# Two of layer 0's four near tiles in three fp32r passes, split through the PSUM bank ps0

**Profiler page.** One profiled execution on the slowest core, in us unless ns is written; L12 is line 12 of the kernel. 1 busy time (PEld: TensorE's weight loads), 2 busy tenths in 40 slices (PEclk: granted clock), 3 DMA queues, 4 the chain that ended last, 5 costly groups with the idle time before them and its releaser, 6 DMA issues.

```text
span 889.5 us, 13353 instructions
## 1 busy us (share of the span) xinstructions
PE 854.1 (96%) x3482; PEld 648.2 (73%) x3482; DVE 749.0 (84%) x2296; ACT 658.0 (74%) x2200; POOL 721.7 (81%) x452
## 2 busy tenths in 40 slices
PE   0699999999999999999999999999999999999998
PEld 0267777777777777777777777777777777777874
DVE  0457898898988999888998989888989889899883
ACT  2187778777877788777878778777888778777752
POOL 6779988988888888888888888888887767777770
DMA  8770632016330442206330253305411063300000
GB/s 186 158 160 4 154 74 60 15 23 138 71 72 3 98 96 42 68 4 157 70 72 3 49 111 72 72 4 124 98 41 36 11 143 69 69 1 1 1 1 0
DMA packets 41521, 58.51 MB, mean 66 GB/s; under 512 B 22148, under 2 KB 29668, under 8 KB 37349
## 3 DMA queue, kind: packets, MB, share of 16 engines
q1 hardware_dynamic: 36869, 55.07, 27.1%
q0 software_dynamic: 4096, 2.11, 1.9%
q10 hardware_dynamic: 480, 0.49, 0.2%
HBM read 54.49 MB, written 3.15 MB: 65 GB/s over the span
## 4 chain that ended last, share of the span: by engine, by line
PE 94%; POOL 2%; DMA 1%; ACT 1%; issue 1%; DVE 0%; ACTq 0%; SPq 0%
PE vec_sums L671 13%; PE vec_sums L672 13%; PE vec_sums L673 13%; PE act_sums L671 13%; PE act_sums L673 13%; PE act_sums L672 13%; PE ps L661 12%; POOL emb L248 2%; PE ps L665 1%; PE vec_sums L775 1%; DMA x_shift<-x_rows 1%; ACT scaled L415 0%; PE ps L654 0%; DMA emb<-table,ids_sb 0%; DMA bases_sb<-bases 0%
## 5 line engine op out<-in xcount | busy, mean ns | idle before, releaser
L415 ACT ACTIVATE scaled<-act_sums,xs 128x128 f32<-128x128 f32 x2048 | 585.0, 369 | 170.8 <-PE act_sums L673 170.1
L587 DVE SCALAR_TENSOR_TENSOR cur<-vec_sums,xs,cur 128x128 f32<-128x128 f32 x1920 | 522.7, 341 | 38.3 <-PE vec_sums L673 36.7
L260 POOL TENSOR_TENSOR scaled<-scaled 128x1024 f32<-128x1024 f32 x192 | 461.0, 2401 | 96.1 <-ACT scaled L415 90.5
L671 PE MATMUL vec_sums<-w_lo,cur_hi 128*128 128x512 f32 x512 | 251.2, 491 | 0.3 <-DVE cur L587 0.3
L671 PE MATMUL act_sums<-w_lo,cur_hi 128*128 128x512 f32 x512 | 201.5, 394 | 2.9 <-DVE cur_lo L534 1.5
L672 PE MATMUL vec_sums<-w_hi,cur_hi 128*128 128x512 f32 x512 | 200.3, 391 | 0.0
L673 PE MATMUL vec_sums<-w_hi,cur_lo 128*128 128x512 f32 x512 | 200.1, 391 | 0.0
L673 PE MATMUL act_sums<-w_hi,cur_lo 128*128 128x512 f32 x512 | 199.8, 390 | 0.0
L672 PE MATMUL act_sums<-w_hi,cur_hi 128*128 128x512 f32 x512 | 199.5, 390 | 0.0
L248 POOL DMA_INDIRECT emb<-table,ids_sb x128 | 122.9, 960 | 34.7 <-issue 25.3
L661 PE MATMUL ps<-z,w 128*128 128x512 f32 x256 | 130.4, 592 | 2.0 <-DVE z L521 2.0
(11 more groups left out here) (69 smaller groups left out, 310.7 us busy)
## 6 DMA issues: line engine op xcount, KB each, us to landing
x_shift<-x_rows SPq DMA_DIRECT2D x128, 256.0 KB, 5.0
x_four<-x_rows SPq DMA_DIRECT2D x124, 64.0 KB, 2.0
x_shift<-x_rows SPq DMA_DIRECT2D x93, 64.0 KB, 5.2
x_rows<-xt SPq DMA_DIRECT2D x21, 128.0 KB, 2.2
emb<-table,ids_sb POOLq DMA_INDIRECT x128, 2.5
scaled<-w SPq DMA_DIRECT2D x4, 512.0 KB, 6.6
wt<-W_top SPq DMA_DIRECT2D x2, 512.0 KB, 6.0
x_rows<-xt SPq DMA_DIRECT2D x3, 96.0 KB, 2.1
```

The costliest lines, as they stand in the source:

```text
L260: nc.gpsimd.tensor_tensor(total, total, halves[:, n], ALU.add).then_inc(part_added, 1)
L415: last = nc.scalar.activation(scaled[:, p % 2, q, e % 2, i * MAPS:(i + 1) * MAPS], act_sums[:, j % ACT_BANKS, i * MAPS:(i + 1) * MAPS], AC ...
L587: nc.vector.scalar_tensor_tensor(out=cur1[:, c % 2, e, :], in0=vec_sums[:, unit % VEC_BANKS, i * MAPS:(i + 1) * MAPS], scalar=factor(c, QU ...
L671: nc.tensor.matmul(bank, hi, w1_lo[:, maps], start=True, stop=False)
```

**Starting point.**

| | before |
|---|---|
| median time | 891.41 us (three runs, 891.36 to 891.62) |
| profiled execution, its time | 891.34 us |
| its span in the trace | 889.5 us |
| TensorE (PE) busy | 854.1 us, 96% |
| VectorE (DVE) busy | 749.0 us, 84% |
| ScalarE (ACT) busy | 658.0 us, 74% |
| GpSimd (POOL) busy | 721.7 us, 81% |
| granted TensorE clock | 1.0 |

**Computes.**

```python
def _cin_forward(inputs, filters):       # inputs: 512 x 32 fields x 32 dims
    x0 = inputs
    prev = inputs
    outs = []
    for W in filters:                    # 32*32 -> 128 maps, then 32*128 -> 128 maps
        z = jnp.einsum('bhd,bmd->bhmd', x0, prev)
        b, h, m, d = z.shape
        z = z.reshape(b, h * m, d)
        cur = jnp.einsum('bpd,pn->bnd', z, W[0])
        cur = jax.nn.relu(cur)
        prev = cur
        outs.append(cur)
    return jnp.sum(jnp.concatenate(outs, axis=1), axis=-1)

z = _cin_forward(e, (filter_0, filter_1))          # e: the gathered embeddings
h = jnp.concatenate([z.reshape(z.shape[0], -1), dense_ctx], axis=1)
h = jnp.maximum(h @ W_top1 + b_top1, 0.0)
h = jnp.maximum(h @ W_top2 + b_top2, 0.0)
y = h @ W_top3
```

**Change tried.** Two of the four near tiles of strips 3 to 31 are made in three fp32r passes. VectorE writes the product of such a tile into `ps0`, ScalarE casts it to `z_hi`, VectorE writes the rest to `z_lo`; the second tile follows through the same bank. The far product of these strips goes through `ps0` too. VectorE's products of a strip are spread from m = 7 of one step to m = 2 of the next, and the tiles' slots on TensorE, the casts' slots on ScalarE and the transposes' bank and slot move. The output layers' `h1` and `h2` lie in `x_shift`.

```diff
-PIECES = 3
+PIECES = 4
+WHOLE = 2
+SPLIT = ST - WHOLE
+PLAIN_STRIPS = 3
...
-TILE_SLOTS = (7, 8, 10, 11)
+TILE_SLOTS = (9, 10, 11, 12)
+SPLIT_HIGH_SLOTS = (3, 7)
 FAR_SLOT = 13
-TURN_SLOT = 3
+TURN_SLOT = 9
...
-FAR_HIGH_SLOT = 7
+FAR_HIGH_SLOT = 1
+PLAIN_FAR_HIGH_SLOT = 7
-FOUR_SLOT = 11
+FOUR_SLOT = 12
...
-        far_whole = z[0:3 * FIELDS, FAR, :]
+        def far_whole(a):
+            return z[0:FAR_ROWS, FAR, :] if a < PLAIN_STRIPS else ps0[0:FAR_ROWS]
...
 ScalarE
+            def split_high(a, t):
+                act.wait_ge(l0_done, a)
+                act.wait_ge(z_ready, PIECES * a + 3 + t)
+                nc.scalar.copy(z_hi[:, t], ps0[:]).then_inc(z_hi_ready, 1)
...
+                    if slot in SPLIT_HIGH_SLOTS and PLAIN_STRIPS <= a + 2 < STRIPS:
+                        split_high(a + 2, SPLIT_HIGH_SLOTS.index(slot))
...
 VectorE, product(a, piece)
+                    nc.vector.tensor_tensor(z[:, near], x_shift[:, s, near],
+                                            ps_four[:].unsqueeze(1).to_broadcast([P, WHOLE, COLS]),
+                                            ALU.mult).then_inc(z_ready, 1)
+                elif piece == 1:
+                    if a >= PLAIN_STRIPS:
+                        dve.wait_ge(acc0_done, a)
+                    nc.vector.tensor_tensor(far_whole(a), x_shift[0:FAR_ROWS, s, FAR], ps_four[0:FAR_ROWS],
                                             ALU.mult).then_inc(z_ready, 1)
                 else:
+                    t = 1 + WHOLE + piece - 2
+                    if a >= PLAIN_STRIPS:
+                        if piece == 2:
+                            dve.wait_ge(far_ready, a + 1)
+                        else:
+                            dve.wait_ge(z_lo_ready, SPLIT * (a - PLAIN_STRIPS) + 1)
+                    nc.vector.tensor_tensor(z[:, t] if a < PLAIN_STRIPS else ps0[:], x_shift[:, s, t], ps_four[:],
                                             ALU.mult).then_inc(z_ready, 1)
+
+            def split_low(a, t):
+                dve.wait_ge(z_hi_ready, SPLIT * (a - PLAIN_STRIPS) + t + 1)
+                nc.vector.scalar_tensor_tensor(out=z_lo[:, t], in0=ps0[:], scalar=1.0, in1=z_hi[:, t].bitcast(F32),
+                                               op0=ALU.mult, op1=ALU.subtract).then_inc(z_lo_ready, 1)
...
 VectorE, step(a), after the chain operations of m
-                    if a + 2 < STRIPS:
+                    if a + 2 < PLAIN_STRIPS:
                         if m < PIECES:
                             product(a + 2, m)
                         if m == 4:
                             far_low(a + 2)
+                    elif a + 2 < STRIPS:
+                        if m == 0:
+                            far_low(a + 2)
+                            product(a + 2, 2)
+                        if m == 1:
+                            split_low(a + 2, 0)
+                        if m == 2:
+                            product(a + 2, 3)
+                        if m == 3:
+                            split_low(a + 2, 1)
+                    if a + 2 < STRIPS:
                         if m == 6:
                             take_cur0(a + 2)
                             add(acc0, acc0_done, a + 2, ps0[:])
+                    if m == 7 and PLAIN_STRIPS <= a + 3 < STRIPS:
+                        product(a + 3, 0)
+                        product(a + 3, 1)
...
 TensorE
             def layer1(a, t):
-                pe.wait_ge(z_ready, PIECES * a + (1, 1, 3, 3)[t])
+                if a >= PLAIN_STRIPS:
+                    if t == 0:
+                        pe.wait_ge(z_lo_ready, SPLIT * (a - PLAIN_STRIPS + 1))
...
-                nc.tensor.matmul(ps0[:], w0[:, t, :], z[:, 1 + t, :], start=(t == 0), stop=False)
+                if a < PLAIN_STRIPS or t < WHOLE:
+                    nc.tensor.matmul(ps0[:], w0[:, t, :], z[:, 1 + t, :], start=(t == 0), stop=False)
+                else:
+                    n = t - WHOLE
+                    nc.tensor.matmul(ps0[:], w0_lo[:, n], z_hi[:, n], start=False, stop=False)
+                    nc.tensor.matmul(ps0[:], w0_hi[:, n], z_hi[:, n], start=False, stop=False)
+                    nc.tensor.matmul(ps0[:], w0_hi[:, n], z_lo[:, n], start=False, stop=False)
```

More of the change, by code:

```diff
@@ L126, in build_cin_tower @@
         z = sb("z", [P, 1 + ST, COLS])
+        z_hi = sb("z_hi", [P, SPLIT, COLS], F32R)
+        z_lo = sb("z_lo", [P, SPLIT, COLS], F32R)
+        w0_hi = sb("w0_hi", [P, SPLIT, MAPS], F32R)
+        w0_lo = sb("w0_lo", [P, SPLIT, MAPS], F32R)
         far = sb("far", [3 * FIELDS, COLS], F32R)
@@ L144, in build_cin_tower @@
         bt2 = sb("bt2", [P, M2])
-        h1 = sb("h1", [P, M1, B])
-        h2 = sb("h2", [P, M2, B])
+        h1 = x_shift[:, 0, 1:1 + M1]
+        h2 = x_shift[:, 1, 1:1 + M2]
         y_sb = sb("y_sb", [1, B])
@@ L185, in build_cin_tower @@
         z_ready = sem("z_ready")
+        w0_split_high = sem("w0_split_high")
+        w0_split = sem("w0_split")
+        z_hi_ready = sem("z_hi_ready")
+        z_lo_ready = sem("z_lo_ready")
         far_hi_ready = sem("far_hi_ready")
@@ L219, in ahead, with far_high_slot @@
             return min(UNITS, unit + 1 + min(LEAD, FIRST_LEAD + (unit + 1) // LEAD_STEP))
+        def far_high_slot(a):
+            if a < 0:
+                return FIRST_FAR_HIGH_SLOT
+            return FAR_HIGH_SLOT if a + 2 >= PLAIN_STRIPS else PLAIN_FAR_HIGH_SLOT
         def place(unit):
@@ L233, in turned_in @@
         def turned_in(a):
-            t, k = divmod(a + PER_TILE - 1, PER_TILE)
+            t, k = divmod(a + PER_TILE, PER_TILE)
             return t if k == 0 and 0 < t < TILES else None
         def turn_bank(first, last):
-            return act_sums[:, 0] if (first, last) == (0, 1) else ps0[:]
+            return act_sums[:, 0] if (first, last) == (0, 1) else ps0[:] if first else ps_four[:]
         block = ctx.enter_context(nc.Block())
@@ L358, in _ @@
             for a in range(2, STRIPS):
-                turn = turned_in(a - 3)
+                turn = turned_in(a - 4)
                 if turn is not None:
@@ L421, in copy_four @@
                 s = a % 2
+                if turned_in(a - 3) is not None:
+                    act.wait_ge(x_copied, turned_in(a - 3) + 2)
                 act.wait_ge(four_in[s], (a // 2 + 1) * FOUR_DMAS * DMA)
@@ L431, in far_high @@
                 act.wait_ge(z_ready, PIECES * a + 2)
-                nc.scalar.copy(far[:], far_whole).then_inc(far_hi_ready, 1)
+                nc.scalar.copy(far[:], far_whole(a)).then_inc(far_hi_ready, 1)
+            def split_high(a, t):
+                act.wait_ge(l0_done, a)
+                act.wait_ge(z_ready, PIECES * a + 3 + t)
+                nc.scalar.copy(z_hi[:, t], ps0[:]).then_inc(z_hi_ready, 1)
             def step(a):
@@ L441, in step @@
                         take_xs((a + 2) // PER_TILE, XS_SLOTS.index(slot))
-                    if slot == TURN_SLOT and turn is not None:
+                    if slot == TURN_SLOT + 1 and turn is not None:
                         copy_x(turn)
-                    if slot == (FAR_HIGH_SLOT if a >= 0 else FIRST_FAR_HIGH_SLOT) and a + 2 < STRIPS:
+                    if slot == far_high_slot(a) and a + 2 < STRIPS:
                         far_high(a + 2)
+                    if slot in SPLIT_HIGH_SLOTS and PLAIN_STRIPS <= a + 2 < STRIPS:
+                        split_high(a + 2, SPLIT_HIGH_SLOTS.index(slot))
                     if a == -1 and slot == FIRST_FOUR_SLOT:
@@ L458, in _ @@
             nc.scalar.copy(w0_far[:], w0_far_raw[:]).then_inc(w0_high, 1)
+            act.wait_ge(w0_ready, 2)
+            nc.scalar.copy(w0_hi[:], w0[:, WHOLE:ST]).then_inc(w0_split_high, 1)
             for i in range(W1_PARTS):
@@ L504, in _ @@
         def _(dve):
-            near = [slice(1, 1 + ST // 2), slice(1 + ST // 2, 1 + ST)]
+            near = slice(1, 1 + WHOLE)
             def product(a, piece):
@@ L515, in product @@
                         dve.wait_ge(far_ready, a)
-                if piece == 1:
-                    nc.vector.tensor_tensor(z[0:FAR_ROWS, FAR], x_shift[0:FAR_ROWS, s, FAR], ps_four[0:FAR_ROWS],
+                    nc.vector.tensor_tensor(z[:, near], x_shift[:, s, near],
[5 more added lines that the diff above has]
+                    nc.vector.tensor_tensor(far_whole(a), x_shift[0:FAR_ROWS, s, FAR], ps_four[0:FAR_ROWS],
                                             ALU.mult).then_inc(z_ready, 1)
                 else:
-                    tiles = near[piece // 2]
-                    nc.vector.tensor_tensor(z[:, tiles], x_shift[:, s, tiles],
-                                            ps_four[:].unsqueeze(1).to_broadcast([P, ST // 2, COLS]),
+                    t = 1 + WHOLE + piece - 2
[5 more added lines that the diff above has]
+                    nc.vector.tensor_tensor(z[:, t] if a < PLAIN_STRIPS else ps0[:], x_shift[:, s, t], ps_four[:],
                                             ALU.mult).then_inc(z_ready, 1)
```

(36 more changed lines are left out.)

**Predicted.** A ring of waits through ps0 (26.7 us, against some 25.2 us of TensorE work) was taken to lengthen each step by 1.15 us; over 29 steps 33 us, so 891.4 + 33 = 925 us, range 906 to 936.

**Effect.** Slower: a run takes 5.3% more time than it did.

The changed kernel takes 938.67 us (median of four, 937.96 to 938.90) where the kernel before takes 891.38 us beside it. The ratio is 1.053, with a 95% interval of 1.0512 to 1.0548: 47.3 us slower. The forecast was slower, 925 us, with a range that ended at 936.

The account below looks back on a forecast made before the run.

Parts of the forecast that it names:

- the ring: Loop of waits through ps0: layer 0's first tile, far tile, ScalarE's cast, VectorE's work, next strip's first tile; 26.7 us.
- TensorE stands still about 1.5 us a step before slot 9: Layer 0's first tile waits there for VectorE's second split, so each step grows by 1.15 us.
- The ring takes 26.7 us: Sum of 8.85 us on TensorE, 1.48 through ScalarE's cast, 16.3 on VectorE and 0.1 for the last hand-over.
- TensorE's part: First tile to end of far tile: 11.93 us before, less 2.7 for two slots and 0.35 for two tiles, 8.85.
- VectorE's part: VectorE's work without a pause, from its read of ps0 through the splits: 16.3 us, plus 0.1 for the last hand-over.
- The step before takes 25.56 us: One step of 16 slots on TensorE in the kernel before repeats every 25.56 us (405.61 to 431.17).
- Three passes take about 10 us from TensorE: Two layer 0 tiles in each of 29 strips take about 0.69 us instead of 0.86, saving about 10 us.
- VectorE's total work rises by about 1 us a step and still fits: VectorE's whole work in a step grows by about 1 us and still fits in the step.
- The waits of ScalarE for the new products look short: ScalarE's waits for the products that VectorE now writes were expected to be short; no size given.
- The strongest way to the other side: Shorter VectorE operations on ps0 or an earlier cast: ring below 25.2 us, TensorE dense, 881 us; chance of faster 0.13.

**Why the prediction was right in direction and too small.**

The kernel became 47.3 us slower (891.4 to 938.7 us, ratio 1.053, interval 1.0512 to 1.0548). The main cause is the order of VectorE's work in a step. Between its read of a strip's sums in the bank `ps0` and the second split of the next strip it now runs 16.7 us without a pause. TensorE waits for the end of that run (for the split, before the first tile of layer 0) and for banks of `vec_sums` that are released inside it. The step of 25.69 us became 27.32, and 29 x 1.63 = 47.3. With the far product and its split moved out of that run the kernel took 896.1 us, although VectorE did the same operations. The direction and the ring were forecast; its length was not, and the measured time lies above the range.

- *A ring of waits through `ps0` binds (first tile, far tile, ScalarE's cast, VectorE's run, first tile of the next strip), and TensorE stands still about 1.5 us a step before slot 9, where layer 0's first tile waits for the second split.* The ring was right, the place of the waiting was not. Moving a 0.3 to 0.8 us add from VectorE's idle time into the run, with no work added, made the kernel 16.7 us slower; doing the add twice, with the second one outside the run, cost 1.0 us for 49.9 us of added work. The wait before slot 9 was 0.4 us: most of TensorE's idle time came earlier, 24.9 us in all on banks of `vec_sums`. The banks form a second ring of nearly the same length, which the prediction did not have. With the two split products in SBUF and the first tile no longer waiting for the second split, the kernel still took 918.3 us, a step of 26.63.
- *The ring takes 26.7 us.* This is the step that failed: it took 27.31. Both parts were sized too short.
  - TensorE's part, first tile to the end of the far tile, is 9.08 us and not 8.85. The forecast put the first tile down at 0.86 us, its length in a dense stream. Behind a wait it takes 1.13 us, since the 0.16 us that it would share with the pass ahead of it are gone and it takes 0.1 us longer itself.
  - VectorE's part is 16.76 us with the last hand-over and not 16.4. The far split, the product behind it and the chain operation behind that each start only when the one ahead of them has ended (446.55, 447.27 and 448.00), where VectorE's other hand-overs here overlap by about 0.1 us. That makes 2.18, 0.72 and 0.73 us of what was put down as 2.07, 0.60 and 0.60. Only the product has a wait in the program for the operation ahead of it, so such waits are not the reason for all three; no run tests what is.

  The missing 0.6 us is 17 us over 29 steps.
- *The step before takes 25.56 us.* The mean is 25.69, since one step in four holds the transposes; after the change they run while TensorE would wait, and all steps are 27.32. This made the forecast 3.8 us too long, and by luck hid part of the first error. 925 + 17.4 - 3.8 is 938.6, the measured time. The range ended 2.7 us below it, too narrow for a sum in which each 0.1 us of the ring counts 29 times.
- *Three passes take about 10 us from TensorE.* The passes do take 0.23 us each, and the gain shows in single steps, not in a total. With the split products in SBUF and the far product and its split later in the step, both rings were open and the time was 890.5 us, level with before (0.9993, interval 0.9984 to 1.0003). A step without transposes and without waits of TensorE took 25.18 us there against 25.56 before, but 8 of the 29 steps took 26.2 to 26.6, and VectorE was busy 25.78 us of a stretch of 26.00.
- *VectorE's total work rises by about 1 us a step and still fits.* Right for the changed kernel: its busy time rose from 749.0 to 778.0 us, which is 83% of the span, and the step did not move when 1.67 us of work was added outside the run.
- *The waits of ScalarE for the new products look short.* They cost nothing: ScalarE waited 29 times, 22.8 us in all and 1.1 us at most, and VectorE never waited for these casts.
- *The strongest way to the other side, a ring below 25.2 us and 881 us.* It did not happen: the ring is 2 us longer than that.

**What to carry to other kernels.**

When an instruction gets a wait on another engine, follow the loop until it comes back to itself and add up everything in it, unrelated work that shares the engine's order too; compare that sum, and not the busy share, with the dense step. Then look for the second loop, such as the release of buffers by the same engine, before expecting the step to fall back to the dense one. Add a margin for instructions that start after a wait (a tile of 0.86 us took 1.13 here), since the error is multiplied by the number of steps. Nor is the idle time of an engine the whole price of its waits: here each cost about 0.27 us more than it showed.

**What the runs showed of the hardware.**

With all of layer 0's products in SBUF, the far split (a VectorE operation, now with both inputs in SBUF) took 2.66 us beside a GpSimd addition that was already running, and ended 0.55 us after it. The same split with one input in PSUM took 0.69 us beside GpSimd additions of the same kind. That one placement, with the clock that TensorE lost behind the long waits, was worth 88.7 us of the kernel (1007.0 to 918.3 us).

The trace of the kernel before has the same thing in small. Its far split had both inputs in SBUF too and took 0.68 to 1.57 us. This one ended at 412.31, 0.54 us after the addition beside it (the timelines of VectorE and of GpSimd):

```profile
411.39 0.92 DVE L528 SCALAR_TENSOR_TENSOR far<-z,far 32x512 fp32r<-32x512 f32 x1
...
409.37 2.40 POOL L260 TENSOR_TENSOR scaled<-scaled 128x1024 f32<-128x1024 f32 x1 [0.44 <-ACT scaled L415]
```

So the length of such an operation is set by when it starts against the addition, and a mean of it does not carry over to another place in the step.

The Trainium skill, page "SBUF — State Buffer", section "Who interferes with whom", says that a VectorE instruction with two SBUF inputs contends with a GpSimd instruction that reads SBUF. The section "Summary: rules for kernel authors" of that page of the Trainium skill says that of two such instructions the one that issues second is blocked until the first has finished. The traces agree: the split ended 0.55 us behind the addition that had begun before it, and with an input in PSUM it did not wait.

In the steps of the changed kernel, waits of TensorE up to 0.6 us at a time, 35 us in all, left the granted clock at 1.0. With all products in SBUF, after a wait of up to 2.6 us in a step, it fell to 0.51 for a stretch of 3.4 us, and passes started 0.43 us apart instead of 0.23.
